# Plain fp32 products in place of split ones, and weights loaded onto dead tiles, in a Mamba-and-experts layer

## The edit

Input projection, shared up-projection, gate and experts' products are one plain fp32 matmul for each of the two halves of the contracted axis; the split copies, their casts and subtractions are gone. The layout of scan tiles is reordered so that each expert's weights have a place of their own and can be loaded straight onto scan tiles that are dead by then: eight experts in the last four chunks, eight behind them. The input block has four buffers in place of two. The four steps behind the last chunk are a hand-ordered tail, with the routing ahead of the shared expert, and the table of tiles is made in it. In the expert loop VectorE copies the transposed rows, ScalarE the transposed hidden values.

```diff
         def tensor(pe):
-            def product(out, left, right, first=True):
+            def product(out, left, right):
                 for d in range(KD):
-                    for a in range(2):
-                        pe.matmul(out, left(0, d), right(a, d), start=d == 0 and a == 0, stop=False)
-                for d in range(KD):
-                    mm = pe.matmul(out, left(1, d), right(0, d), start=False, stop=d == KD - 1)
+                    mm = pe.matmul(out, left(d), right(d), start=d == 0, stop=d == KD - 1)
                 return mm
...
+        EARLY = (0, 1), (2, 3), (4, 6), (7,)
...
-                if n == NC - QB:
+                if n >= NC - QB:
                     sp.wait_ge(dt_read, BATCH)
-                    sp.wait_ge(ulo_ready, BLOCKS)
                     sp.wait_ge(conv_made, BLOCKS * NG)
-                    first_loads(sp)
+                    sp.wait_ge(z_made, NC - QB)
+                    sp.wait_ge(y_made, NC - QB)
+                    for e in EARLY[n - (NC - QB)]:
+                        weights.load(sp, e)
...
+            sp.wait_ge(y_made, NC)
+            sp.wait_ge(z_made, NC)
+            sp.wait_ge(rows_ready, 2 * BATCH)
+            for e in range(NE):
+                if e not in sum(EARLY, ()):
+                    weights.load(sp, e)
+            store_sum(NC - 5)
+            plan.pads(sp)
+            for m in range(NC - 4, NC):
+                store_sum(m)
...
+            turn_x1(NC - 1)
+            logits(NC - 1)
+            go_down(NC - 4)
+            slice_up(PAIRS - 1, 0)
+            rank(BLOCKS - 1)
+            slice_up(PAIRS - 1, 1)
+            go_down(NC - 3)
+            for f in range(2, FG):
+                slice_up(PAIRS - 1, f)
+            go_down(NC - 2)
+            plan.spread_out(pe, PY)
+            go_down(NC - 1)
...
-            dve.wait_ge(win_hi, 1)
-            dve.tensor_tensor(win[:, 1], win_raw[:, :, 0:WIDE], win[:, 0], ALU.subtract).then_inc(win_lo, 1)
...
+            choose(BLOCKS - 1)
+            weigh(BLOCKS - 1)
+            add_ranks(BLOCKS - 1)
+            give_slots(BLOCKS - 1)
...
         def load(sp, e):
-            sp.dma_start(raw[:, e % STAGE, 0:UP], up[:, e].rearrange("p k n -> p (k n)")).then_inc(raw_in[e % STAGE], 16)
-            sp.dma_start(raw[0:HF, e % STAGE, UP:W], down[:, e].rearrange("p k n -> p (k n)")).then_inc(raw_in[e % STAGE], 16)
+            sp.dma_start(we[:, e, 0:UP], up[:, e].rearrange("p k n -> p (k n)")).then_inc(we_in[e], 16)
+            sp.dma_start(we[0:HF, e, UP:W], down[:, e].rearrange("p k n -> p (k n)")).then_inc(we_in[e], 16)
...
-            def product(out, x, rows, at_col, width, lo_ready, t):
+            def product(out, x, rows, at_col, width):
...
                 for j in range(2):
-                    term(j, 0, 0, start=j == 0, stop=False)
-                    term(j, 0, 1, start=False, stop=False)
-                pe.wait_ge(lo_ready, t + 1)
-                term(0, 1, 0, start=False, stop=False)
-                return term(1, 1, 0, start=False, stop=True)
+                    mm = pe.matmul(out, x[:, j * P:(j + 1) * P],
+                                   we[0:rows].rearrange("p e n -> p (e n)")[:, bass.ds(at_col + j * width, width)], start=j == 0, stop=j == 1)
+                return mm
...
+            def copy_rows(t, k):
+                dve.wait_ge(xT_made, t + 1)
+                dve.tensor_copy(xT[:, k % 2], pX[k % 2][:, 0:DM]).then_inc(xT_ready, 1)
...
             for t in range(TILES):
                 hide(t, t)
-                if t >= 1:
-                    lo_hidden(t - 1, t - 1)
                 if t + 1 < TILES:
-                    lo_rows(t + 1, t + 1)
+                    copy_rows(t + 1, t + 1)
                 pick(t, t)
```

More of the change, by code:

```diff
@@ L58 @@
 COLS = P + NE
+GROUP = 8
+EXPERT_WIDTH = KD * 2 * FI + 2 * DM
 RING = 8
@@ L123, with __init__, numbers, lay_out @@
 class Programs:
-    def __init__(self, sync, gpsimd, tensor, scalar, vector, first_loads=None):
-        self.first_loads, self.sync, self.gpsimd, self.tensor, self.scalar, self.vector = first_loads, sync, gpsimd, tensor, scalar, vector
+    def __init__(self, sync, gpsimd, tensor, scalar, vector):
+        self.sync, self.gpsimd, self.tensor, self.scalar, self.vector = sync, gpsimd, tensor, scalar, vector
+class Weights:
+    def __init__(self, load):
+        self.load = load
+class Plan:
+    def __init__(self, nc, kept, keep, sem):
+        self.nc, self.kept = nc, kept
+        self.free = keep("free", [P, NE], I32)
+        self.cnt = keep("cnt", [P, NE])
+        self.cnti = keep("cnti", [P, NE], I32)
+        self.tiles = keep("tiles", [P, NE])
+        self.ones_e = keep("ones_e", [P, NE])
+        self.ends = keep("ends", [P, NE])
+        self.jump = keep("jump", [P, NE])
+        self.tile_no = keep("tile_no", [P, 2])
+        self.past = keep("past", [P, 2, NE])
+        self.found = keep("found", [P, 2, 2])
+        self.jumped = keep("jumped", [P, 2])
+        self.spread = keep("spread", [P, 2, COLS])
+        self.expert = keep("expert", [P, COLS])
+        self.table = keep("table", [P, 2, COLS], I32)
+        self.nums = sem("nums")
+        self.free_ready = sem("free_ready")
+        self.spread_ready = sem("spread_ready")
+        self.spread_made = sem("spread_made")
+        self.table_ready = sem("table_ready")
+        self.own = sem("plan_own")
+    def numbers(self, pool):
+        pool.iota(self.tile_no[:], [[P, 2]], base=0, channel_multiplier=1,
+                  allow_small_or_imprecise_dtypes=True).then_inc(self.nums, 1)
+        pool.memset(self.ones_e[:], 1.0).then_inc(self.nums, 1)
+    def lay_out(self, dve):
+        own, kept = Steps(dve, self.own), self.kept
+        own.done(dve.tensor_tensor(self.cnt[:], kept.place[:], kept.reg0[:], ALU.subtract))
+        own.done(dve.tensor_scalar(self.cnti[:], self.cnt[:], float(P - 1), float(P), ALU.add, ALU.max))
+        own.done(dve.tensor_scalar(self.cnti[:], self.cnti[:], 7, None, ALU.arith_shift_right))
+        own.done(dve.tensor_copy(self.tiles[:], self.cnti[:]))
+        dve.wait_ge(self.nums, 2)
+        own.done(dve.tensor_tensor_scan(self.ends[:], self.ones_e[:], self.tiles[:], 0.0, ALU.mult, ALU.add))
+        own.done(dve.tensor_scalar(self.jump[:], self.tiles[:], -float(P), float(REGION), ALU.mult, ALU.add))
+        own.done(dve.tensor_tensor(self.past[:], bc(self.tile_no[:], 2, [P, 2, NE]), bc(self.ends[:], 1, [P, 2, NE]), ALU.is_ge))
+        own.done(dve.tensor_reduce(self.found[:, 0], self.past[:], AX.X, ALU.add))
+        own.done(dve.tensor_tensor(self.past[:], self.past[:], bc(self.jump[:], 1, [P, 2, NE]), ALU.mult))
+        own.done(dve.tensor_reduce(self.jumped[:], self.past[:], AX.X, ALU.add))
+        own.done(dve.scalar_tensor_tensor(self.found[:, 1], self.tile_no[:], float(P), self.jumped[:], ALU.mult, ALU.add))
+        for i in range(2):
+            for j, n in enumerate((P, NE)):
+                dve.tensor_scalar(self.spread[:, i, j * P:j * P + n], kept.ident[:, 0:n], self.found[:, i, j:j + 1], None,
+                                  ALU.mult).then_inc(self.spread_ready, 1)
+    def spread_out(self, pe, bank):
+        pe.wait_ge(self.spread_ready, 4)
+        for j in range(2):
+            mm = pe.matmul(bank[:, j * COLS:(j + 1) * COLS], self.kept.ones[:], self.spread[:, j], start=True, stop=True)
+        mm.then_inc(self.spread_made, 1)
+    def write_down(self, dve, bank, width):
+        dve.wait_ge(self.spread_made, 1)
+        dve.tensor_scalar(self.table[:, 0], bank[:, 0:COLS], float(NE - 1), float(width), ALU.min, ALU.mult).then_inc(self.table_ready, 1)
+        dve.tensor_scalar(self.table[:, 1], bank[:, COLS:2 * COLS], float(NE * REGION), None, ALU.min).then_inc(self.table_ready, 1)
+        dve.tensor_copy(self.expert[:], bank[:, 0:COLS]).then_inc(self.table_ready, 1)
+    def pads(self, sp):
+        sp.wait_ge(self.free_ready, 1)
+        for h in range(0, NE, GROUP):
+            _, values = self.nc.values_load_multi_w_load_instructions(
+                self.free[0:1, h:h + GROUP], [mybir.EngineType.SP], min_val=0, max_val=NE * REGION - P,
+                skip_runtime_bounds_check_because="a region has 128 rows more than there are tokens")
+            for value in values:
+                sp.dma_start(self.kept.x_rows[bass.ds(value, P), :], self.kept.padrow[:]).then_inc(self.kept.padded, 16)
@@ L158, in build @@
         )
-        scan = mamba(nc, kept, uT, u, w_in, conv_w, conv_b, dt_bias, a_log, d_skip, norm_w, w_out, gate, up, down)
-        rows = experts(nc, kept, up, down)
+        plan = Plan(nc, kept, keep, kept.sem)
+        scan = mamba(nc, kept, plan, uT, u, w_in, conv_w, conv_b, dt_bias, a_log, d_skip, norm_w, w_out, gate, up, down)
+        rows, weights = experts(nc, kept, plan, up, down)
         with nc.Block() as block:
@@ L163, in _ @@
             def _(sp):
-                scan.sync(sp, rows.first_loads)
+                scan.sync(sp, weights)
```

(201 more changed lines are left out.)

491 lines of the change are left out of this document (150 added, 341 removed).

## The program it belongs to

```python
x = layernorm(x + mamba(x))          # x @ W_in.T, conv, scan over 4 x 1024 tokens, x @ W_out.T
def ffn(x):
    shared = (silu(x @ Wg.T) * (x @ Wu.T)) @ Wd.T * sigmoid(x @ sgate.T)     # width 704
    topk_w, topk_ids = top_k(softmax(x @ gate.T), 4)
    for e in range(16):
        coef = sum(where(topk_ids == e, topk_w, 0))
        acc += ((silu(x @ w13[e, :176].T) * (x @ w13[e, 176:].T)) @ w2[e].T) * coef
    return shared + acc
out = layernorm(x + ffn(x))
```

## Baseline

| | |
|---|---|
| median of 3 runs | 1181.2 us |
| the profiled execution: time, span | 1185.98 us, 1184.2 us |
| TensorE busy | 993.7 us (84%) |
| VectorE, ScalarE, GpSimd busy | 746.4, 597.2, 563.1 us |
| scan, first matmul to last chunk's normalised rows | 13 to 698.8 us |
| experts, first transpose to last product | 785.8 to 1117 us |

### Profiler output for the unedited kernel

The page is one execution under the profiler, slowest core; times in us unless marked ns, Lnnn a source line. Parts: engine busy times, 40 slices in busy tenths (PEclk is TensorE's granted clock), DMA queues, the critical chain, the costliest instruction groups (busy, mean ns, idle before and its releaser), DMA issues. The chain is left out here.

```text
span 1184.2 us, 20115 instructions
## 1 busy us (share of the span) xinstructions
PE 993.7 (84%) x5908; PEld 845.4 (71%) x5908; DVE 746.4 (63%) x2203; ACT 597.2 (50%) x1340; POOL 563.1 (48%) x496
## 2 busy tenths in 40 slices
PE   5379999999999999999999985049999999999700
PEld 4257787778877888877787773039999999999600
DVE  4457688777787676886787453435555555555355
ACT  3456446464556455463654323245555555555414
POOL 0022324454455436353545364227666666667612
PEclk8669899998999899998999888559999999999955
DMA  5000360211011101111113113846777777777585
GB/s 177 24 24 10 106 207 20 73 52 42 33 52 56 65 33 43 40 35 48 35 48 96 42 68 119 223 131 114 120 118 120 120 119 118 120 118 121 71 344 224
DMA packets 84433, 110.25 MB, mean 93 GB/s; under 512 B 12073, under 2 KB 70377, under 8 KB 84201
## 3 DMA queue, kind: packets, MB, share of 16 engines
q0 software_dynamic: 26832, 36.13, 18.4%
q1 hardware_dynamic: 56345, 68.65, 18.2%
q10 hardware_dynamic: 1152, 4.19, 0.9%
HBM read 53.08 MB, written 55.59 MB: 92 GB/s over the span
## 5 line engine op out<-in xcount | busy, mean ns | idle before, releaser
L1373 POOL DMA_INDIRECT sums<-yo,y_row x143 | 222.3, 1555 | 114.2 <-ACT yo L1465 50.7
L1391 PE MATMUL bank<-we,xT 128*128 x858 | 180.2, 346 | 1.6 <-ACT xT L1445 1.6
L562 POOL DMA_INDIRECT x_rows<-x,sloti x128 | 138.2, 1080 | 45.3 <-issue 29.7
L1391 PEld LDWEIGHTS bank<-we,xT 128*128 128x128 f32 x858 | 138.8, 191 | 15.7 <-issue 2.8
L1547 DVE TENSOR_TENSOR hbe<-gse,bank 128x176 f32<-128x176 f32 x143 | 48.4, 338 | 153.7 <-ACT gse L1456 153.7
L1391 PE MATMUL bank<-we,hTe 88*128 x858 | 136.0, 294 | 0.0
L601 PE MATMUL bank<-x1T,sup 128*128 128x256 f32 x704 | 126.1, 303 | 2.9 <-DVE hf L1082 2.9
L1391 PEld LDWEIGHTS bank<-we,hTe 88*128 88x128 f32 x858 | 110.7, 190 | 0.2
L591 POOL TENSOR_TENSOR rstd<-vare,half 128x1 f32<-128x1 f32 x32 | 17.9, 560 | 195.0 <-DVE vare L1207 195.0
L601 PEld LDWEIGHTS bank<-x1T,sup 128*128 128x128 f32 x704 | 103.0, 197 | 10.6 <-DVE hf L1082 4.8
L835 ACT ACTIVATE gs<-bank 128x256 f32<-128x256 f32 x80 | 30.7, 384 | 153.6 <-PE bank L603 153.3
(11 more groups left out here) (217 smaller groups left out, 2228.6 us busy)
## 6 DMA issues: line engine op xcount, KB each, us to landing
xr<-x_rows SPq DMA_DIRECT2D x143, 132.5 KB, 2.5
ys<-sums SPq DMA_DIRECT2D x24, 512.0 KB, 10.5
sums<-padrow SPq DMA_DIRECT2D x2, 4096.0 KB, 15.9
raw_e<-in_up SPq DMA_DIRECT2D x16, 352.0 KB
uTb<-in_uT SPq DMA_DIRECT2D x8, 512.0 KB, 4.1
ut<-in_u SPq DMA_DIRECT2D x32, 128.0 KB, 2.0
sums<-acc SPq DMA_DIRECT2D x32, 128.0 KB, 1.7
out_dram<-res_c ACTq DMA_DIRECT2D x8, 512.0 KB, 3.5
```

The source lines that it names most:

```text
L562: pool.indirect_dma_start(kept.x_rows, bass.IndirectOffsetOnAxis(ap=sloti[:, m % SLOTS, j:j + 1].bitcast(U32), axis=0), x1[:, m % SLOTS], ...
L1373: pool.indirect_dma_start(kept.sums[t % TABLES], bass.IndirectOffsetOnAxis(ap=y_row[:, r:r + 1].bitcast(U32), axis=0), yo[:, t % YO], None ...
L1391: return pe.matmul(out, x[:, a, j * P:(j + 1) * P], we[0:rows].rearrange("p e a n -> p (e a n)")[:, bass.ds(at_col + (b * W + j * width), ...
```

## Timing with the edit

Slower: a run takes 1.6% more time than it did.

The changed kernel takes 1197.94 us (median of 4 runs, 1196.54 to 1200.23) against 1182.26 us before on the same chip: a ratio of 1.0163 (95% interval 1.0128 to 1.0197), slower by 1.6%. The profiled spans differ by 13.4 us (1184.2 and 1197.6).

What follows compares the result with a forecast made beforehand. TensorE was taken to set the pace in both long stages, scan and experts. Scan +33, start -6, expert loop +36 and gap -49 us sum to +14, so 1195 us, range 1168 to 1222.

Steps and rivals of the forecast that it cites:

- The gap: Between scan and experts: no weight splits, weights loaded under the scan's tail, earlier routing; 87 us falls to about 38, -49.
- The expert loop: Experts' stage, 143 tiles: longer 352-wide product and waiting for the row copy, taken as 0.25 us a tile, +36 us.
- The wait: Expert tile: TensorE waits a little for the next rows' copy behind VectorE's hidden product; 0.10 of the 0.25 us.
- The length: Expert tile: the plain 352-wide product goes from about 1.03 to 1.18 us, 0.15 us a tile.
- the rest of the tile: Expert tile outside the up product: the down product was to stay near 0.86 us, with nothing added.
- The scan: Scan: 80 wide and 176 narrow plain products add 25 + 25 us on TensorE, a third hidden in waits: +33.
- the start gains 6 us: Kernel start: no splitting of the input weights, -6 us.
- The sum: Whole kernel: 33 - 6 + 36 - 49 = +14, so 1195 us; slower by over 1% given chance 0.54.
- The way named to end not slower: Scan waits swallow most added work and the expert tile pays only its 0.15 us: about 1170 us.

## Afterwards

### Why the prediction was right, and where two of its terms were wrong

The main cause of the slowdown is the expert loop, 53.7 us longer over 143 tiles: its plain products are longer, and TensorE waits for the row copy that now stands behind VectorE's hidden product. This outweighs the 48.5 us that the gap between scan and experts lost, and the scan adds 8.1 us.

- The gap. It was forecast that the splits would vanish, the weights would arrive under the scan, routing would start earlier, and 38 us of routing, scatters and row loading would be left (-49 us). 38.9 us were left (-48.5): 15.9 us of the gain lie ahead of the last scatter, since routing ends sooner, and 32.6 us behind it, where weights had been split. With all weights loaded behind the last chunk instead, the first tile began 14.4 us later and the kernel took 1211.77 us, so the early loading is a part of this gain.
- The expert loop. The direction and both mechanisms were forecast: a longer up product, +0.15 us a tile, and TensorE waiting "a little" for the row copy behind VectorE's hidden product, which leaves 0.10 us of the 0.25 us a tile taken in all (+36 us). It was +53.7 us, and both terms were too small. The wait: putting the copy ahead of the hidden product, one line moved, took 22.3 us off the whole kernel (1175.67 us) and 25.6 us off the loop, a tile going from 2.64 to 2.49 us, where 0.10 us a tile would be 14 us. The length: issuing the products as six fp32r matmuls, with the low-order terms and most experts' weights left out, took 29.5 us off (1168.47 us) and 30.4 us off the loop, where 0.15 us a tile would be 21 us. Both together took 50.1 us off (1147.83 us), and then the loop is as long as it was before the change. The plain up product itself came out as forecast, 1.19 us with the wait gone against 1.18 (and 1.09 before the change against 1.03); what the forecast put at nothing is the rest of the tile, transposes and down product, which take 1.30 us against 1.20 with fp32r matmuls.
- The scan. It was forecast that plain products put 50 us of work on TensorE, of which "I let a third of it vanish in existing waits" (+33), and that the start gains 6 us. The work was there, 1.72 us for a wide product as forecast and 0.905 for a narrow one in place of 0.86. But far more of it vanished: a chunk went from 20.13 to 20.75 us (chunks 4 to 32), 17.3 us in all, and 0.8 us came behind the last chunk's start. With those products alone issued as fp32r again the kernel took 1177.92 us, and a chunk was back at its old length: 0.68 us of 1.6 us of added work was on the path. By an estimate from that run most of the rest went into TensorE's idle time (0.28 us) and the granted clock (0.5 us), which from 300 to 640 us averaged 0.97 before, 0.99 after and 0.96 with the fp32r products. The start gained more than forecast: the fourth chunk begins 10.0 us earlier (107.25 against 117.23), with the splits of the input weights, the first blocks and the shared weights gone; no run tells these apart.
- The sum. +14 us was forecast, and the spans differ by 13.4. Two terms were off by nearly the same amount in opposite ways, the scan 19 us too dear (+27 with its start against +8.1) and the loop 18 us too cheap (+36 against +53.7). The direction was reasoned; that the time came out to a few us was luck. The way named to end not slower, that the scan's waits swallow most of the added work and a tile pays only its 0.15 us, came true in its first half and not in its second, where a tile paid 0.38 us.

One reading would have brought the loop's term nearer in advance: its chain from one up product to the next, written out with the new order of VectorE's instructions. The rows of the kernel before held the gate, the hidden product and the copy. The Trainium skill says in "Perfetto Trace Analysis", section "Tensor Engine Instruction (MATMUL, LD_WEIGHTS)", that TensorE's end times are estimates and not measured. This case agrees: the stage shows 340.00 us busy of 340, and moving one VectorE instruction still takes 22.3 us off the kernel.

### What to carry to other kernels

Where an engine looks full, write out the loop's chain from one of its instructions to the same one in the next round, and look at what ended the idle time of its weight loads (the share put down to "issue" fell from 45.0 to 3.3 us with the wait, the total only from 74.8 to 52.1): what sits on that chain by program order alone can be moved at little cost. When work is taken off one engine and given to another, its place in the new engine's order counts as much as its length; the row copy took 0.42 us of VectorE, which was busy for 112 us of 340, and still cost 0.15 us in every tile. Replacing three fp32r terms by one plain fp32 matmul trades casts and subtractions for longer products: here the products' length cost 30.4 us in the expert loop and 0.68 us a chunk in the scan, while the gap in which weights had been split shrank by 48.5 us, early loading and the new tail included.

### What the runs showed of the hardware that was not expected

In the scan the granted clock moved with the products: from 300 to 640 us its mean is 0.99 with plain products, 0.96 with fp32r ones in their place and 0.97 in the kernel before. It has two levels there, 1.00 (2.4 GHz) and 0.50 (1.2 GHz). With the fp32r products it is at the lower one in three stretches, 24 us together; just before the first and the third TensorE had waited 1.87 us for a copy of ScalarE's, before the second no wait is shown. With plain products it is there once, for 7 us, and no wait is shown before it. So less work on TensorE came with a lower mean clock; which of the two drives the other was not tried.

Fewer records are not less work: the up product of a tile has four records in place of six, and takes 1.19 us where nothing delays it (902.44 to 903.63 with the row copy moved ahead), in place of 1.09 us (904.26 to 905.35 in the kernel before).
